# A new timetable for the first attention, squares further ahead in the tokenizer, and keys spread by head in place of queries

**Trace summary.** One profiled execution on the slowest core, in us unless ns is written; L12 is line 12 of the kernel. 1 busy time (PEld: TensorE's weight loads), 2 busy tenths in 40 slices (PEclk: granted clock), 3 DMA queues, 4 the chain that ended last, 5 costly groups with the idle time before them and its releaser, 6 DMA issues.

```text
span 1413.6 us, 26944 instructions
## 1 busy us (share of the span) xinstructions
PE 1208.1 (85%) x9226; PEld 1105.6 (78%) x9226; DVE 944.5 (67%) x2350; ACT 884.6 (63%) x3172; POOL 438.3 (31%) x467
## 2 busy tenths in 40 slices
PE   6987777786699999999779999999970059999998
PEld 4877677775589999999669999999850049999998
DVE  4455876655488888888557888888848863333333
ACT  1565787765389999999668989898842012222232
POOL 0001021020333333333043334344314225555555
PEclk9997999998699999999989999999975579999999
DMA  9202002000000000000000000000022000000000
GB/s 372 90 1 68 2 1 68 1 2 1 0 2 1 1 2 2 2 1 2 11 1 1 2 2 2 1 1 2 1 78 79 0 1 1 11 10 8 3 11 13
DMA packets 7857, 30.41 MB, mean 22 GB/s; under 512 B 2094, under 2 KB 4894, under 8 KB 6174
## 3 DMA queue, kind: packets, MB, share of 16 engines
q1 hardware_dynamic: 7724, 28.69, 6.0%
HBM read 26.92 MB, written 1.77 MB: 20 GB/s over the span
## 4 chain that ended last, share of the span: by engine, by line
PE 60%; DVE 9%; ACT 4%; issue 1%; POOL 1%; POOLq 0%; DVEq 0%; ACTq 0%
PE bank L1394 6%; PE bank L1359 6%; PE bank L1325 4%; DVE f_eq L1652 4%; PE bank L1385 4%; PE bank L1345 3%; PE bank L1368 3%; PE bank L1329 3%; PE bank L1326 3%; PE bank L1327 3%; PE bank L1328 3%; PE bank L1731 2%; PE bank L1716 2%; PE bank L1718 2%; PE bank L1717 2%; PE bank L1736 2%
## 5 line engine op out<-in xcount | busy, mean ns | idle before, releaser
L1163 ACT ACTIVATE t_p<-bank,t_nmax 108x108 f32<-108x108 f32 x792 | 266.6, 352 | 29.7 <-DVE t_nmax L713 29.0
L1837 POOL TENSOR_TENSOR f_hid_lo<-f_hid,f_hid_hi 128x432 fp32r<-128x432 f32 (+2 forms) x144 | 145.7, 1013 | 158.7 <-ACT f_hid_hi L1823 158.7
L713 DVE TENSOR_REDUCE t_nmax<-bank 108x4 f32<-108x432 f32 x198 | 119.8, 605 | 111.5 <-PE bank L1359 111.4
L999 POOL TENSOR_TENSOR t_sq<-t_raw 108x768 f32<-108x768 f32 x88 | 141.9, 1612 | 168.9 <-ACT t_raw L1103 168.4
L1359 PE MATMUL bank<-t_kT,t_qT 128*108 128x108 f32 x1584 | 188.8, 263 | 3.9 <-ACT t_p L1163 1.4
L1793 DVE SCALAR_TENSOR_TENSOR f_hid<-bank,f_maskT 128x432 f32<-128x432 f32 (+2 forms) x144 | 80.3, 557 | 163.9 <-PE bank L1720 162.7
L1359 PEld LDWEIGHTS bank<-t_kT,t_qT 128*108 128x108 f32 x1584 | 181.4, 179 | 10.2 <-ACT t_p L1163 8.3
L1823 ACT CAST f_hid_hi<-f_hid 128x432 fp32r<-128x432 f32 (+2 forms) x144 | 73.9, 513 | 179.4 <-DVE f_hid L1793 179.4
L1163 ACT ACTIVATION_READ_ACCUMULATOR t_p<-bank,t_nmax 108x1 f32 x792 | 164.7, 208 | 0.0
L731 DVE TENSOR_TENSOR t_p<-t_p,t_rinv 108x432 f32<-108x432 f32 x198 | 146.0, 737 | 6.8
L1171 ACT COPY t_pT<-bank 108x432 f32<-108x432 f32 x198 | 102.4, 518 | 44.0 <-PE bank L1368 43.0
(11 more groups left out here) (227 smaller groups left out, 3233.2 us busy)
## 6 DMA issues: line engine op xcount, KB each, us to landing
A_x<-in_x SPq DMA_DIRECT2D x5, 1728.0 KB, 18.5
A_w<-in_tok_w SPq DMA_DIRECT2D x5, 768.0 KB, 7.1
f_raw_down<-in_w_proj SPq DMA_DIRECT2D x1, 2304.0 KB, 8.7
out_tokens<-h SPq DMA_DIRECT2D x21, 81.0 KB
f_raw<-in_w_mfc SPq DMA_DIRECT2D x1, 1536.0 KB, 7.5
f_raw<-in_w_mfc SPq DMA_DIRECT2D x2, 768.0 KB, 12.3
W_raw<-in_wC SPq DMA_DIRECT2D x1, 1159.0 KB
W_raw<-in_wC SPq DMA_DIRECT2D x2, 579.5 KB
```

The costliest lines, as they stand in the source:

```text
L713: dve.tensor_reduce(b.nmax[:, 4 * c:4 * c + 4], self.sbank[(3 * g + c) % 2][0:GT, 0:4 * GT].rearrange("p (a n) -> p a n", n=GT), AX.X, ALU ...
L999: pool.tensor_tensor(sq, v, v, ALU.mult).then_inc(s["sq"], 1)
L1163: act.activation(b.p[g % 2][:, m, :], self.sbank[(3 * g + c) % 2][0:GT, n * GT:(n + 1) * GT], ACT.Exp, bias=b.nmax[:, m:m + 1], accum_out= ...
L1837: pool.tensor_tensor(self.hid_lo[m % 4][:, c], self.hid[m % 4][:, c], self.hid_hi[m % 4][:, c].bitcast(F32), ALU.subtract).then_inc(s["lo" ...
```

**Starting point.**

| what | us |
|---|---|
| time, median of 3 runs (1405.73 to 1414.64) | 1408.65 |
| the profiled execution's own time | 1416.0 |
| its span in the profile | 1413.6 |
| TensorE busy with matmuls (85% of the span) | 1208.1 |
| VectorE busy (67%) | 944.5 |
| ScalarE busy (63%) | 884.6 |
| GpSimd busy (31%) | 438.3 |

**Computes.**

```python
h = tok(x)                                                        # layer norm over 3840 inputs, then a projection to 192
h = h + attn(layernorm(h), ...)                                   # 12 heads of 16: the first attention, "B"
h = h + ffn(layernorm(h), ...)                                    # a gated attention, 12 heads of 64, "C"
h = h + attn1(layernorm(h), ...)                                  # 12 heads of 64, "D"
h = h + mlp(layernorm(h), ...)                                    # feed-forward with a mask of chosen columns

# in each attention, for each image and head:
scores = jnp.einsum('bihd,bjhd->bhij', q, k) / scale
p = jax.nn.softmax(scores, axis=-1)
attn = jnp.einsum('bhij,bjhd->bihd', p, v)
```

**Modification.**

1. Tokenizer: three squares ahead on ScalarE in place of two; VectorE finishes group n - 1 ahead of the statistics of group n; B's first steps are taken at other groups, and more of them.
2. B has a timetable of its own on TensorE, VectorE and ScalarE, of 24 turns in place of 23: the weighing of the third chunk moves to the next turn, the values and the projection of a group to the turn after its transposes. B's first keys and queries become steps that can be taken inside the tokenizer.
3. B's projection of the values has one bank in place of two; the other bank takes the queries' and keys' turns, which leave the two `tbank`s to the inputs and probabilities.
4. In all attentions the keys are spread by head (`kS`) and the queries are not (`qT`). The weights are laid out on the host with keys first. One score matmul then has the queries of a tile as its weights and the keys of all its heads as moving columns: 216 columns for two heads in C and D, 432 for four in B, in place of 108 for each.

```diff
 # tokenizer, VectorE
         for n in range(GROUPS):
             if n + 1 < GROUPS:
                 sum_squares(n + 1)
-            statistics(n)
             if n:
                 finish(n - 1)
-
-            if n in (9, 10, 11, 13, 14, 16, 20):
+            statistics(n)
+
+            if n in (4, 5, 6, 8, 9, 10, 15, 17, 19):
                 next(ahead, None)
...
 # tokenizer, ScalarE
-        square(0)
-        square(1)
+        for n in range(3):
+            square(n)
         for n in range(GROUPS):
             root(n)
-            if n + 2 < GROUPS:
-                square(n + 2)
-            if n in (10, 11, 13, 14, 19, 20):
+            if n + 3 < GROUPS:
+                square(n + 3)
+            if n in (6, 7, 9, 10, 13, 14, 17, 18, 20):
                 next(ahead, None)
...
 # tokenizer, TensorE
-            if n in (18, 19, 20):
+            if n in (12, 13, 16, 17, 18, 20):
                 next(ahead, None)
...
-    b.qT = [plan(f"t_qT{s}", [128, HEADS, GT]) for s in two]
-    b.kT = [plan(f"t_kT{s}", [128, 6, GT]) for s in two]
+    b.kS = [plan(f"t_kS{s}", [128, HEADS, GT]) for s in two]
+    b.qT = [plan(f"t_qT{s}", [128, 6, GT]) for s in two]
...
-        self.qbank, self.sbank, self.tbank = bank[0:2], bank[2:4], bank[4:6]
+        self.qbank, self.sbank, self.tbank = bank[0:1] if kind == "B" else bank[0:2], bank[2:4], bank[4:6]
+        self.qkbank = bank[1:2] if kind == "B" else None
...
 # VectorE, attention B
+        for g in range(GROUPS + 2) if kind == "B" else ():
+            this, before = g < GROUPS, 0 < g <= GROUPS
+            if this:
+                row_max(g, 0)
+            if before:
+                weigh(g - 1, 2)
+            if g + 1 < GROUPS:
+                spread_k(g + 1)
+            if g + 4 < GROUPS:
+                norm_apply(g + 4)
+            if this:
+                row_max(g, 1)
+                weigh(g, 0)
+            if g + 6 < GROUPS:
+                norm_stats(g + 6)
+            if g >= 2:
+                residual(g - 2)
+            if this:
+                row_max(g, 2)
+                weigh(g, 1)
+            if g + 2 < GROUPS:
+                values_in(g + 2)
+            if beside:
+                beside(dve, g)
...
 # ScalarE, attention B
+        for g in range(GROUPS + 2) if kind == "B" else ():
+            this, before = g < GROUPS, 0 < g <= GROUPS
+            if this:
+                exps(g, 0)
+            if g >= 2:
+                copy_o(g - 2, 0)
+            if before:
+                copy_p(g - 1, 0)
+            if g + 3 < GROUPS:
+                copy_x(g + 3)
+            if this:
+                exps(g, 1)
+            if before:
+                copy_p(g - 1, 1)
+            if g + 1 < GROUPS:
+                copy_qk(g + 1, 1)
+            if g and g + 5 < GROUPS:
+                norm_root(g + 5)
+            if this:
+                exps(g, 2)
+            if before:
+                copy_p(g - 1, 2)
+            if beside:
+                beside(act, g)
...
 # TensorE, the scores of all attentions
-            for n in range(4):
+            per = self.per_tile
+            for n in range(0, 4, per):
+
                 hd = 4 * c + n
-                mm = pe.matmul(o[0:GT, n * GT:(n + 1) * GT], b.qT[g % 2][:, hd, :], b.kT[g % 2][:, hd // self.per_tile, :],
-                               start=masked, stop=True, skip_group_check=True)
+                mm = pe.matmul(o[0:GT, n * GT:(n + per) * GT], b.qT[g % 2][:, hd // per, :],
+                               b.kS[g % 2][:, hd:hd + per, :], start=masked, stop=True, skip_group_check=True)
             mm.then_inc(s["S"], 1)
...
 # TensorE, attention B
+        for g in range(GROUPS + 2) if kind == "B" else ():
+            this, before = g < GROUPS, 0 < g <= GROUPS
+            if this:
+                scores(g, 0)
+            if g + 1 < GROUPS:
+                turn_qk(g + 1, 0)
+            if before:
+                turn_p(g - 1, 0)
+            if g >= 2:
+                values(g - 2, 0)
+            if g + 3 < GROUPS:
+                turn_x(g + 3)
+            if this:
+                scores(g, 1)
+            if before:
+                turn_p(g - 1, 1)
+            if g >= 2:
+                output(g - 2)
+            if g + 1 < GROUPS:
+                turn_qk(g + 1, 1)
+            if this:
+                scores(g, 2)
+            if before:
+                turn_p(g - 1, 2)
+            if g + 2 < GROUPS:
+                project(g + 2, 0)
```

More of the change, by code:

```diff
@@ L604, in __init__ @@
         self.turns = [("x", g, 0) for g in range(3)] + [("qk", 0, u) for u in range(self.qk_uses)]
-        for g in range(GROUPS + 1):
+        for g in range(GROUPS + 1) if small else ():
+            before, more = g > 0, g + 1 < GROUPS
+            self.turns += [("qk", g + 1, 0)] if more else []
+            self.turns += [("p", g - 1, 0)] if before else []
+            self.turns += [("x", g + 3, 0)] if g + 3 < GROUPS else []
+            self.turns += [("p", g - 1, 1)] if before else []
+            self.turns += [("qk", g + 1, 1)] if more else []
+            self.turns += [("p", g - 1, 2)] if before else []
+        for g in range(GROUPS + 1) if not small else ():
             before, more = g > 0, g + 1 < GROUPS
@@ L633, in by_vector, with banks_of, place, evacuated @@
         return turn[0] == "qk" and (self.kind == "D" and turn[2] >= 2 or self.kind == "B" and turn[2] == 0)
[L635 to L645, removed]
+    def banks_of(self, turn):
+        return self.qkbank if self.qkbank and turn[0] == "qk" else self.tbank
+    def place(self, at):
+        banks = self.banks_of(self.turns[at])
+        return sum(self.banks_of(t) is banks for t in self.turns[:at])
+    def evacuated(self, eng, what, g, n=0, last_user=False, and_earlier=False):
+        if g < 0:
+            return
+        at = self.turns.index((what, g, n))
+        if last_user:
+            banks = self.banks_of(self.turns[at])
+            same = [i for i in range(at) if self.banks_of(self.turns[i]) is banks]
+            if len(same) < len(banks):
+                return
+            at = same[-len(banks)]
+        late = sum(self.by_vector(t) for t in self.turns[:at + 1])
+        by_vector = self.by_vector(self.turns[at])
+        if and_earlier or not by_vector:
+            after(eng, self.s["Tev"], at + 1 - late)
+        if late and (and_earlier or by_vector):
+            after(eng, self.s["kev"], late)
     def turn_bank(self, what, g, n=0):
-        return self.tbank[self.turns.index((what, g, n)) % 2]
+        at = self.turns.index((what, g, n))
+        banks = self.banks_of(self.turns[at])
+        return banks[self.place(at) % len(banks)]
     def head_rows(self, hd):
@@ L732, in weigh, with scale_q @@
                               ALU.mult).then_inc(s["pn"], 1)
-        def scale_k(g, u):
+        def scale_q(g, u):
             after(dve, s["T"], self.turned("qk", g, u))
@@ L739, in scale_k @@
             src = self.turn_bank("qk", g, u)[:, 0:3 * GT].rearrange("p (a n) -> p a n", a=3)
-            dve.tensor_tensor(b.kT[g % 2][:, t0:t0 + 3, :], src,
+            dve.tensor_tensor(b.qT[g % 2][:, t0:t0 + 3, :], src,
                               self.head_scale[:, 6 + t0:9 + t0].unsqueeze(2).to_broadcast([128, 3, GT]),
@@ L768, in tail_split, with spread_k @@
                                   AX.X, ALU.add).then_inc(t.s["pool"], 1)
-        def spread_q(g):
+        def spread_k(g):
             after(dve, s["T"], self.turned("qk", g, 0))
@@ L774, in spread_q @@
             shape = [128, 3, 4, GT]
-            dve.tensor_tensor(b.qT[g % 2][:, :, :].rearrange("p (t j) n -> p t j n", j=4),
+            dve.tensor_tensor(b.kS[g % 2][:, :, :].rearrange("p (t j) n -> p t j n", j=4),
                               src.unsqueeze(2).to_broadcast(shape),
@@ L790, in values_in @@
             after(dve, s["PV"], nth(g - 4, 1, 0))
-            dve.tensor_copy(b.v[g % 4][:, 0:384], self.qbank[g % 2][0:GT, 0:384])\
+            dve.tensor_copy(b.v[g % 4][:, 0:384], self.qbank[0][0:GT, 0:384])\
                .then_inc(s["Qev"], 1)
@@ L855, in vector @@
             for k in range(2):
-                dve.memset(b.qT[k][:, :, :], 0.0).then_inc(s["init"], 1)
+                dve.memset(b.kS[k][:, :, :], 0.0).then_inc(s["init"], 1)
         if kind == "C":
@@ L914, in vector @@
         if kind == "D":
-            scale_k(0, 2)
-            scale_k(0, 3)
+            scale_q(0, 2)
+            scale_q(0, 3)
         if kind == "B":
-            spread_q(0)
+            spread_k(0)
+        yield
+        for g in range(GROUPS + 2) if kind == "B" else ():
[22 more added lines that the diff above has]
+                beside(dve, g)
+        if kind == "B":
+            return
         for g in range(GROUPS):
@@ L937, in vector @@
             gate_step(4)
-            if kind == "B" and more:
-                spread_q(g + 1)
             weigh(g, 0)
@@ L946, in vector @@
             row_max(g, 2)
```

(79 more changed lines are left out.)

**Estimate beforehand.** It took the fullest engine, TensorE, plus partly exposed weight casts to bound the first attention once the copy wait went; 28 us there, 6 in the tokenizer and 4 in scores sum to 38, giving 1371 us, range 1348 to 1396.

**After the run.** The kernel now needs 3.4% less time.

| what | before | after |
|---|---|---|
| time, median, us | 1411.37 (1405.73 to 1414.64, 4 runs) | 1362.99 (1361.65 to 1363.47, 4 runs) |
| way to the first scores of the first attention, us | 115.6 | 99.7 |
| first attention (B), first scores to last sum into h, us | 234.0 | 197.2 |
| distance of two output projections in B, mean of 21, us | 10.21 | 8.50 |
| the same in a quiet turn, without weight casts, us | 10.2 | 7.6 |

The kernel became faster: the ratio of the times is 0.966, with a 95% interval of 0.9623 to 0.9697. Of the 52.4 us between the two profiled spans, 15.9 lie ahead of the first scores and 36.7 in the first attention.

The account below looks back on a forecast made before the run.

Parts of the forecast that it names:

- The first attention: First attention (B): period falls from 9.96 to 8.5 us over 22 groups, 33 us, less some 5 us: 28 us gained.
- The forecast period of 8.5 us: First attention: new distance of output projections, 7.9 us for TensorE plus weight casts coming partly into the path.
- one more half-empty turn at the end: End of the first attention: the new timetable's extra turn was to cost some 5 us of the 33 us.
- The step that failed: First attention: without each projection's 2.08 us wait for the t_oT copy, the period falls to the fullest engine's need.
- The fullest engine: First attention: TensorE sets the period once the wait goes, 0.79 x 9.96 = 7.9 us a turn.
- The casts: First attention, ScalarE: weight casts of 2.12 us, so far hidden in slack, come partly into the path.
- The tokenizer: Tokenizer: a third square ahead and the earlier finish take part of 9 us, more attention start is hidden: 6 us gained.
- The scores of C and D: Other attentions, TensorE full: wider score matmuls save about 0.03 us a chunk over 132 chunks, 4 us.
- The other side: First attention's casts and single bank make new waits costing the 28 us, longer start lengthens tokenizer: 1418 us; no separate chance.

**Why the prediction came out inside its range.**

The prediction said 1371 us and the kernel took 1363.0; it said 38 us gained, and 48 came. The direction and the places were right; the reason given for the largest term was not enough, and the terms for the tokenizer and for the scores were mis-sized. That the total came this near is partly luck: the tokenizer's term was some 10 us too small, the scores' some 3 us too large, and the largest, 28 us, came out near its measured worth on a reason that by itself is worth a small part of it.

The main cause of the gain is the first attention's new timetable with its banks: with the old ones put back, and all else as changed, the kernel took 1392.2 us, 29.2 us more. The second is the tokenizer's squares ahead with the finish first: with the old ones the kernel took 1377.5 us, 14.5 us more. Some 4 to 5 us come from the attention's earlier steps inside the tokenizer, by the time of the first scores in that last kernel (111.7 us, against 115.6 before; counted from the tokenizer's first second moment, 76.2 against 80.9). The score matmuls for several heads at once bring nothing that the runs' spread would show: by head again, the kernel took 1363.9 us.

**The first attention: 28 us forecast.** The forecast period of 8.5 us is the measured mean, 8.50; it was 10.21, so 21 distances give 35.9 us. The stage gained 36.7 us by the two profiled executions, of which the one before was 4.6 us above its median; putting the old timetable back cost 29.2. Two figures in the forecast were off. The 9.96 us taken for the old period came from two late turns; the mean was 10.21. And 5 us were put down for one more half-empty turn at the end, which isn't there: from the start of the last chunk of scores to the start of the last sum into h it was 9.5 us before (340.04 to 349.55) and 9.6 after (287.28 to 296.92).

**The step that failed is the reason.** The prediction said that each projection waits 2.08 us for the copy of the attention's result (t_oT), and that with this wait gone the period falls to what the fullest engine needs. With the projection alone moved half a turn later, in the kernel before, that wait was gone and the kernel took 1406.3 us against 1414.0 on the same chip, a ratio of 0.996: the quiet turn went from 10.2 to 9.6 us. TensorE then waited for the next thing that ScalarE did behind the third exponentials, the copy of the keys, 19.7 us in 13 waits. With that copy moved ahead too, the quiet turn (one without weight casts) stayed at 9.6 us, the kernel took 1415.0 us, and TensorE waited for VectorE to empty a shared bank, 24.5 us in 14 waits. The turn was a ring through the orders of TensorE, VectorE and ScalarE, and the wait that the trace named was only the one that came last. (That the turn is one ring is argued from these waits; the runs show that each wait, once removed, was replaced by the next.) The new timetable opens the ring in several places, and it needs them all: with the queries' copy alone put back behind the third exponentials the kernel took 1389.7 us (26.7 more), without the bank of their own for queries and keys 1384.1 (21.1 more), with the third chunk alone weighed in its own turn 1380.5 (17.5 more). These sum to 65 us where the whole timetable is worth 29, so they can't be added: it looks as if each closes much the same ring again, but no two of them were put back together.

**The fullest engine** was said to be TensorE, at 79% of 9.96 us, 7.9 us a turn. In the turns without weight casts this step held: they take 7.60 us, of which TensorE is busy 7.56, ScalarE 6.74 and VectorE 6.72, and with one score matmul for each head, where TensorE has some 0.09 us more to do in a turn, they take 7.67. Over 165 us of the stage VectorE leads, with 145.2 us against TensorE's 141.5, but 15 of these are multiplies held up by GpSimd (last section).

**The casts** do come into the path, as was said: the old turns took 10.2 us without them and 10.2 to 10.6 with them, at the full clock; the new ones take 7.6 us without, and 9.2 to 11.6 us with the preparation of the next weights beside them. So the first eight distances between projections, in which most of C's weights are prepared, give 5.3 of the 35.9 us, and the other thirteen 30.6. ScalarE's casts were in the forecast; VectorE's own share of the preparation, the means and the centring of 1.75 us each, and GpSimd's subtractions (below) were not. What each of these costs was not run apart.

**The tokenizer: 6 us forecast, 15.9 measured** up to the first scores (17.1 counted from the first second moment, a matmul that each group of tokens has once). The term was sized from TensorE's busy time, 66.7 of 76 us, as if only 9 us were free. But spread-out matmuls are counted to their modelled ends, so a TensorE that waits a little in each group looks busier than it is: from 50 to 100 us it is busy 46.0 us, 3.26 us in each period of 3.54. The period of a group tells more: 3.54 us before, 2.82 after, 0.72 us for each of the steady groups. The trace of the kernel before had the 2.82 us too, in its first four groups. It had a ring here as well: VectorE waited 21.7 us in 14 groups for the squares, and ScalarE 19.1 us for VectorE.

**The scores of C and D: 4 us forecast, 1.4 measured** (C 0.5, D 0.9), no more than single executions differ. No row gave the 0.03 us a chunk of the forecast, but it came out right: before 0.76 us, and in C's timeline of the kernel after

```profile
478.24 0.89 PE L1431 MATMUL bank<-t_kS,t_qT 128*108 128x216 f32 x4
478.97 0.54 PE L1440 MATMUL bank<-ident,t_p 108*108 108x108 f32 x4
```

it is 478.97 - 478.24 = 0.73 us. What failed is the step that TensorE, "full" with 309.3 of 316 us busy, sets the pace there, so that a shorter chunk would shorten the turn. The projections of C stay 14.44 us apart, before and after. The Trainium skill, page "Perfetto Trace Analysis", section "Identifying the Most-Contended Engine", says that TensorE's matmul busy share is not a good measure of how close one is to roofline. The trace agrees, in that a TensorE busy 308 of 315 us gained nothing from a shorter chunk. The waits of C hold one on ScalarE, before (527 to 643 us) and after (474 to 590 us):

```profile
ACT t_g L1184 <- DVE t_g L811: 7.4, 8, 1.0
```

```profile
ACT t_g L1232 <- DVE t_g L838: 7.3, 8, 1.0
```

ScalarE goes from one instruction to the next but for this wait on VectorE. That the two set C's pace is argued from these rows and wasn't tried. The Trainium skill, page "Perfetto Trace Analysis", section "Matmuls", holds larger matmuls to be more efficient than smaller ones. Here a quarter as many in B and half as many in C and D gave 0.03 us a chunk, and 0.9 us of the kernel, less than its runs differ.

**The other side**, new waits through the single bank for queries and keys that end at 1418 us, did not come as a loss: the turns beside the casts are the long ones, 9.2 to 11.6 us, but the bank was the opposite, a part that the gain needs. Without it the kernel took 21.1 us more.

**What to carry to other kernels.**

When no engine is full (here 71 to 79%) and one wait stands out in each turn, look for the ring: follow what releases that wait round to the same instruction of the next turn, and list all that stands in the in-order queues between. Taking the last wait away alone moved 0.4% here; taking the whole ring apart (a copy ahead of the exponentials, a bank of its own, the last chunk's work in the next turn) moved 2%. And judge TensorE's room by the distances between starts, not by its busy share: a group of the tokenizer that waited for nothing took 2.82 us, the steady ones 3.54, with TensorE counted as busy for 3.26 of them.

**What the runs showed that was not expected.**

The VectorE multiplies of two SBUF tensors (the weighings, t_p times t_rinv) that started during a GpSimd subtraction lasted until that had ended. The timelines of the kernel after, of GpSimd and of VectorE:

```profile
193.30 5.08 POOL L496 TENSOR_TENSOR wC_lo<-W_rawb,wC_lo 1x2318 fp32r<-1x2318 f32 x1 [15.69 <-ACT wC_lo L477]
```

```profile
194.94 3.91 DVE L758 TENSOR_TENSOR t_p<-t_p,t_rinv 108x432 f32<-108x432 f32 x1
```

The multiply took 3.91 us in place of its median of 0.61, and ended at 198.85, GpSimd at 198.38. Five of these weighings took 3.0 to 4.1 us in the new timetable, 18.0 us in all, 15 more than five at the median, and each ended 0.46 to 0.48 us after a subtraction. In B of the kernel before none started until a subtraction was nearly over, and the longest took 0.92. The Trainium skill, page "SBUF — State Buffer", section "SBUF: two separate sides", says that a GpSimd instruction that reads SBUF and a VectorE instruction with two SBUF inputs share a port pair that the first to start holds to its end; the trace agrees for GpSimd starting first, with 3.91 us. What a timetable that keeps the two apart would gain was not run.

The granted clock differed with the order too. With the projection and the keys' copy moved in the kernel before, it was 0.91 from 120 to 280 us, and the kernel took 1415.0 us, against 1408.6 for the kernel before on the same chip. With the old timetable in the changed kernel, whose TensorE waited over 2 us in each turn, it was 1.00 in the same stretch. What decides between the two is not shown.
